# Gated cross-attention block: 308 probabilities transposed in pieces of 128, 128 and 52 in place of three of 103

### What does this kernel compute?

```python
logits = jnp.einsum('BTKGH,BSKH->BKGTS', q, k, preferred_element_type=jnp.float32)
masked = jnp.where(mem_mask[:, None, None, None, :], logits, MASK_FILL)
probs = jax.nn.softmax(masked, axis=-1).astype(x.dtype)
enc = jnp.einsum('BKGTS,BSKH->BTKGH', probs, v).reshape(B, T, NUM_HEADS, HEAD_DIM)
return jnp.einsum('BTNH,NHD->BTD', enc, out_w)
...
x = x + jnp.tanh(g_xattn[0]) * _L0_xattn_ref(_layernorm(x, axis=-1), ctx_1024, ...)
x = x + jnp.tanh(g_ffn[0]) * _L0_ffn_ref(_layernorm(x, axis=-1), ...)
x = x + jnp.tanh(g_xattn[1]) * _L1_xattn_ref(_layernorm(x, axis=-1), ctx_1024, ctx_1024, ...)
x = x + jnp.tanh(g_ffn[1]) * _L1_ffn_ref(_layernorm(x, axis=-1), ...)
```

### What was edited?

The pieces are 128, 128 and 52 columns. The third transpose reads 128 columns from column 192 on, so its rows 64 to 127 are the 52 remaining probabilities and 12 zeros. After ScalarE's copy, VectorE overwrites rows 0 to 63 of the high buffer's third piece with the low part of rows 64 to 127. The rows of the values' product are laid out alike: its third piece holds the last 52 rows twice, at row 0 and at row 64. One product of the third piece with the values' high part thus sums high x high and low x high, and a second one with their low part sums the rest. A tile has 6 + 2 = 8 products. VectorE's subtraction becomes two instructions, of 2 x 128 columns on 128 partitions and of 128 columns on 64 partitions; ScalarE gets one more small copy in kvT (twice in the program), and the cleared buffer v_pad grows from 2 x 309 to 2 x 384 columns.

```diff
-PCH = -(-LOGITS // 3)
-PPAD = 3 * PCH
+PTAIL = 64
+PPAD = 2 * P + PTAIL
...
-        v_pad = sb("v_pad", [P, 2, PPAD])
-        vo_h, vo_l = sb("vo_h", [PCH, 3, D], F32R), sb("vo_l", [PCH, 3, D], F32R)
+        v_pad = sb("v_pad", [P, 2, PPAD + PTAIL])
+        vo_h, vo_l = sb("vo_h", [P, 3, D], F32R), sb("vo_l", [P, 3, D], F32R)
...
-        pT_h, pT_l = sb("pT_h", [PCH, 2, 3, P], F32R), sb("pT_l", [PCH, 2, 3, P], F32R)
+        pT_h, pT_l = sb("pT_h", [P, 2, 3, P], F32R), sb("pT_l", [P, 2, 2, P], F32R)
...
-                    nc.scalar.activation(pT_h[:, t % 2, :, :], side_of("pT", g, t)[0:PCH, 0:3 * P].rearrange("p (k t) -> p k t", k=3),
+                    nc.scalar.activation(pT_h[:, t % 2, :, :], side_of("pT", g, t)[:, 0:3 * P].rearrange("p (k t) -> p k t", k=3),
                                          ACT.Copy).then_inc(pT_hi.sem, 1)
...
+                    tail = 2 * P - (HEADS - 1) * CTX
+                    last = nc.scalar.activation(v_pad[HEAD:, 1, PPAD:PPAD + CTX - tail], bank[HEAD:, P + tail:P + CTX], ACT.Copy)
                     last.then_inc(kvT_hi.sem, 1)
...
-                    v.tensor_tensor(pT_l[:, t % 2, :, :], side_of("pT", g, t)[0:PCH, 0:3 * P].rearrange("p (k t) -> p k t", k=3),
-                                    pT_h[:, t % 2, :, :].bitcast(F32), ALU.subtract).then_inc(pT_lo.sem, 1)
+                    bank = side_of("pT", g, t)
+                    v.tensor_tensor(pT_l[:, t % 2, :, :], bank[:, 0:2 * P].rearrange("p (k t) -> p k t", k=2),
+                                    pT_h[:, t % 2, 0:2, :].bitcast(F32), ALU.subtract)
+                    v.tensor_tensor(pT_h[0:PTAIL, t % 2, 2, :], bank[PTAIL:, 2 * P:3 * P], pT_h[PTAIL:, t % 2, 2, :].bitcast(F32),
+                                    ALU.subtract).then_inc(pT_lo.sem, 1)
...
-                            pairs = [p for p in range(2) if k * PCH < (p + 1) * PAIR and (k + 1) * PCH > p * PAIR]
+                            pairs = [p for p in range(2) if k * P < (p + 1) * PAIR and (k + 1) * P > p * PAIR]
                             for p in pairs:
-                                last = mm(bank[0:PCH, m * D:(m + 1) * D], v_pad[:, p, k * PCH:(k + 1) * PCH], out_w[:, p, :],
+                                last = mm(bank[:, m * D:(m + 1) * D], v_pad[:, p, k * P:(k + 1) * P], out_w[:, p, :],
                                           start=m == 0 and p == pairs[0], stop=p == pairs[-1])
...
                     for k in range(3):
-                        last = nc.tensor.transpose(bank[0:PCH, k * P:(k + 1) * P], probs[:, t, k * PCH:(k + 1) * PCH], ident)
+                        at = min(k * P, PPAD - P)
+                        last = nc.tensor.transpose(bank[:, k * P:(k + 1) * P], probs[:, t, at:at + P], ident)
...
-                        last = split_mm(bank[:, m * D:(m + 1) * D],
-                                        [(pT_h[:, m, k, :], pT_l[:, m, k, :], vo_h[:, k, :], vo_l[:, k, :]) for k in range(3)], start=m == 0)
+                        split_mm(bank[:, m * D:(m + 1) * D],
+                                 [(pT_h[:, m, k, :], pT_l[:, m, k, :], vo_h[:, k, :], vo_l[:, k, :]) for k in range(2)], start=m == 0, stop=False)
+                        mm(bank[:, m * D:(m + 1) * D], pT_h[:, m, 2, :], vo_h[:, 2, :])
+                        last = mm(bank[:, m * D:(m + 1) * D], pT_h[:, m, 2, :], vo_l[:, 2, :], stop=True)
```

More of the change, by code:

```diff
@@ L629, in stage @@
                         nc.scalar.activation(vo_h[:, 2 * n:2 * n + cols, :].rearrange("p k d -> p (k d)"),
-                                             side_of("vo", r, n)[0:PCH, 0:cols * D], ACT.Copy).then_inc(vo_hi.sem, 1)
+                                             side_of("vo", r, n)[:, 0:cols * D], ACT.Copy).then_inc(vo_hi.sem, 1)
                 elif kind == "kp":
@@ L793, in stage @@
                         dve.wait_ge(vo_hi.sem, vo_hi.at(r, n))
-                        v.tensor_tensor(vo_l[:, 2 * n:2 * n + cols, :].rearrange("p k d -> p (k d)"), side_of("vo", r, n)[0:PCH, 0:cols * D],
+                        v.tensor_tensor(vo_l[:, 2 * n:2 * n + cols, :].rearrange("p k d -> p (k d)"), side_of("vo", r, n)[:, 0:cols * D],
                                         vo_h[:, 2 * n:2 * n + cols, :].rearrange("p k d -> p (k d)").bitcast(F32), ALU.subtract).then_inc(vo_lo.sem, 1)
```

### Where does the old version spend its time?

How to read it: one execution, slowest core, us unless ns; L and a number is a source line. 1 busy time by engine, 2 the same in 40 slices (tenths; PEclk the granted TensorE clock), 3 DMA queues, 4 the chain that set the end, 5 groups by cost and what they waited for, 6 DMA issues and landing times.

```text
span 339.1 us, 5685 instructions
## 1 busy us (share of the span) xinstructions
PE 320.3 (94%) x2034; PEld 278.6 (82%) x2034; DVE 234.9 (69%) x525; ACT 180.8 (53%) x413; POOL 167.2 (49%) x163
## 2 busy tenths in 40 slices
PE   7689879899999999999999999999999989999994
PEld 6567767799879988889888898888978968889894
DVE  3785765996746786657965588599977595456773
ACT  3457569534996347875665455544456334334240
POOL 2623665763943475466573794325533233344352
PEclk9967999999999999999999999999999999999999
DMA  7930101100000002000121100000001000100101
GB/s 249 372 109 1 31 2 62 49 13 19 3 0 2 2 0 101 1 2 4 59 64 31 33 1 2 0 0 0 2 1 64 1 2 0 62 2 0 64 0 62
DMA packets 8920, 12.46 MB, mean 37 GB/s; under 512 B 855, under 2 KB 5668, under 8 KB 8894
## 3 DMA queue, kind: packets, MB, share of 16 engines
q1 hardware_dynamic: 8424, 11.64, 10.4%
q10 hardware_dynamic: 470, 0.47, 0.5%
HBM read 10.01 MB, written 2.10 MB: 36 GB/s over the span
## 4 chain that ended last, share of the span: by engine, by line
PE 68%; DVE 15%; ACT 8%; issue 5%; DMA 1%; POOL 1%; DVEq 1%; POOLq 0%; SPq 0%; ACTq 0%
PE side L914 23%; PE up L914 20%; PE ffn_acc L914 20%; PE side L950 3%; DVE hid L895 3%; DVE hid L893 3%; ACT probs L599 2%; DVE T_l L769 2%; DMA wide<-in_wq 1%; ACT T_h L587 1%; DVE var L755 1%; DVE st L745 1%; ACT hid L674 1%; DVE pT_l L846 1%; ACT L599 1%
## 5 line engine op out<-in xcount | busy, mean ns | idle before, releaser
L533 POOL TENSOR_TENSOR hid_l<-hid,hid_h 128x512 fp32r<-128x512 f32 x64 | 84.6, 1326 | 105.0 <-ACT hid_h L689 73.2
L689 ACT ACTIVATE hid_h<-hid 128x512 fp32r<-128x512 f32 x32 | 20.2, 631 | 44.1 <-DVE hid L895 44.1
L483 POOL TENSOR_TENSOR rstd<-var,minus_half 128x2 f32<-128x2 f32 x32 | 25.0, 781 | 28.0 <-DVE var L755 14.3
L914 PE MATMUL ffn_acc<-w_h,hid_h 128*128 128x256 f32 x128 | 37.6, 294 | 0.0
L582 ACT ACTIVATE xn<-x,shift,rstd 128x256 f32<-128x256 f32 x32 | 18.9, 599 | 35.0 <-DVE shift L760 35.0
L914 PE MATMUL ffn_acc<-wo_h,hid_h 128*128 128x256 f32 x128 | 36.3, 283 | 0.9 <-POOL hid_l L533 0.9
L914 PE MATMUL ffn_acc<-w_l,hid_h 128*128 128x256 f32 x128 | 35.8, 279 | 0.0
L914 PE MATMUL ffn_acc<-wo_h,hid_l 128*128 128x256 f32 x128 | 35.8, 279 | 0.0
L914 PE MATMUL ffn_acc<-w_h,hid_l 128*128 128x256 f32 x128 | 35.8, 279 | 0.0
L914 PE MATMUL ffn_acc<-wo_l,hid_h 128*128 128x256 f32 x128 | 35.8, 279 | 0.0
L895 DVE SCALAR_TENSOR_TENSOR hid<-r,small,hid 128x512 f32<-128x512 f32 x32 | 30.9, 965 | 1.1
(11 more groups left out here) (248 smaller groups left out, 935.5 us busy)
## 6 DMA issues: line engine op xcount, KB each, us to landing
r<-in_pieces SPq DMA_DIRECT2D x14, 256.0 KB, 2.6
out_x<-x SPq DMA_DIRECT2D x8, 256.0 KB, 2.2
x<-in_x SPq DMA_DIRECT2D x3, 512.0 KB, 8.9
hid<-in_pieces SPq DMA_DIRECT2D x3, 256.0 KB, 7.7
x<-in_x SPq DMA_DIRECT2D x2, 256.0 KB, 4.0
mask<-in_lora_b SPq DMA_DIRECT2D x1, 512.0 KB, 8.7
rope_q<-in_rope_q SPq DMA_DIRECT2D x1, 384.0 KB, 6.1
mask<-in_mask SPq DMA_DIRECT2D x1, 308.0 KB
```

What stands on the lines that cost most here:

```text
L483: nc.gpsimd.tensor_tensor(rstd[:, n, ts], var[:, n, ts], minus_half[:, ts], ALU.pow).then_inc(rstd_ok.sem, 1)
L533: nc.gpsimd.tensor_tensor(hid_l[:, s, :], hid[:, s, :], hid_h[:, s, :].bitcast(F32), ALU.subtract).then_inc(hid_lo.sem, 1)
L689: nc.scalar.activation(hid_h[:, s, :], hid[:, s, :], ACT.Copy).then_inc(hid_hi1.sem, 1)
L914: return nc.tensor.matmul(out, lhsT, rhs, start=start, stop=stop, skip_group_check=True)
```

### How long did it take before?

| | |
|---|---|
| median of 3 runs | 342.53 us (341.81 to 343.34) |
| the profiled execution's own time | 340.94 us |
| its span | 339.1 us |
| TensorE matmul (PE) busy | 320.3 us, 94% |
| TensorE weight load (PEld) busy | 278.6 us, 82% |
| VectorE (DVE) busy | 234.9 us, 69% |
| ScalarE (ACT) busy | 180.8 us, 53% |
| GpSimd (POOL) busy | 167.2 us, 49% |
| mean granted clock of TensorE | 0.985 |

### What was expected?

It took VectorE and ScalarE to bound the first two groups as often as TensorE, and TensorE almost alone from about 68 us. Sum: 342.5 - 1.9 (saved products) + 0.8 (longer waits) = 341.4 us, range 340.2 to 342.9.

### Did it help?

New time over old: 1.0064, so slower.

The changed kernel takes 343.96 us (20 runs, 342.34 to 346.04), the kernel before beside it 341.91 us (20 runs): a ratio of 1.0064, 95% interval 1.0044 to 1.0084. So it is slower, by 2.1 us between the medians and 2.2 us by the ratio. The forecast was 341.4 us. The profiled execution took 344.0 us, its span is 342.2 us for 339.1, at the same mean granted clock of 0.985.

A forecast was written before the change was run, and what follows sets the result against it.

The forecast's parts named there:

- TensorE gives back 1.9 us, all of it on the path in groups 2 and 3: Attention's value products: 16 fewer at 0.118 us save 1.9 us, fully in groups 2 and 3, elsewhere where TensorE sets pace.
- a chain of unbroken TensorE work: From about 68 us on, the chain of waits is almost unbroken TensorE work, holding all attention of the last two groups.
- 0.16 us a tile on VectorE: Low-part subtraction of the probabilities: splitting it in two adds 0.16 us a tile, 2.5 us of VectorE in all.
- Five waits grow, 0.8 us: TensorE's five waits for the subtraction, 3.2 us together, grow by about 5 x 0.16 = 0.8 us.
- The way to the other side: Later subtraction delays VectorE's following work; group 0 and 1 tiles lose 0.3 us or more: about 344.4 us; slower by >0.5%: 0.08.

### Why was the prediction wrong?

The change made the kernel slower by 2.1 us, 343.96 us beside 341.91 (ratio 1.0064, interval 1.0044 to 1.0084), where 341.4 us and a gain of 0.3% had been forecast. The forecast was 342.5 us for the kernel before, less 1.9 us for TensorE's saved products, plus 0.8 us for longer waits for VectorE. Between 56 and 246 us, where the traces can be compared, TensorE's saving was worth half its size or less, and the cost on VectorE was 2.3 us.

**The main cause** is the second subtraction's change of partitions. It reads partitions 64 to 127 between instructions that read from partition 0 on, and in no trace with it did VectorE overlap such neighbours: the second subtraction started 0.01 us behind the end of the first, where with the same partitions it started 0.08 us ahead of it. A tile's subtraction and the step to the next instruction took 0.47 us before, 0.76 us after, and 0.54 us when the second subtraction read partitions 0 to 63 with the same shape. With that one edit (it spoils the low part of the last 52 probabilities, and leaves all shapes and counts) the kernel took 342.21 us beside 341.65 us of the kernel before (ratio 1.0018, 0.9992 to 1.0044), and between 56 and 246 us its matmuls gained 2.3 us on the changed kernel's. By the ratios, 1.0064 and 1.0018, the edit is worth 1.6 us. This agrees with the Trainium skill, "VectorE: DVE Perf Modes", section "Two Vector instructions with no wait between them": an instruction whose input starts in another group of 32 partitions than the last one read is held until all earlier Vector instructions have finished.

**How this reaches the end.** About 1.0 us of it is one collision. In the last token group VectorE reached the copy of a hidden chunk (hid_h) 0.20 us after GpSimd had started a subtraction for a weight piece; before, it had come 0.09 us ahead of it. The copy then took 1.37 us for 0.41, in both traces of the changed kernel, and TensorE waited 0.89 us for the next tile's probabilities. With only GpSimd's order changed, so that the two do not meet, the copy took 0.43 us and the matmuls fell back by 0.07 us there instead of 1.03. The Trainium skill, "SBUF — State Buffer", section "Who interferes with whom", says that VectorE's copies in their two-port mode and GpSimd exclude each other for a whole instruction; the 1.37 us agree with it. Another 0.5 us comes at 169 us, where TensorE waits for the normalised rows at the end of the same stretch of VectorE work; 0.3 us comes from waits for the subtraction itself in group 1, and 0.3 in group 3 ahead of the collision. Group 2, where TensorE never waits for the subtraction, gives 0.3 us back. Sum from 56 to 246 us: 1.0 + 0.5 + 0.3 + 0.3 - 0.3 and 0.1 of small steps, 2.0 us before rounding. At 56 us the changed kernel's first trace was 0.08 us ahead of that of the kernel before, so that the stretch ahead of it adds nothing there.

**"TensorE gives back 1.9 us, all of it on the path in groups 2 and 3."** The products were sized rightly at 0.118 us each, but not their worth. With the 8 products and a single subtraction again (it leaves out the low part of the last 52 probabilities), the matmuls were 0.69 us ahead at 162 us and 0.36 us ahead at 246 us, and the median was not lower at all (342.58 for 341.65 us, ratio 1.0024, 0.9995 to 1.0052). With two subtractions, the ninth product put back cost 0.7 us over the 12 tiles behind 56 us, for a length of 1.4 us: its full length in group 2, 0.5 us, and 0.2 us in groups 1 and 3 together. So the forecast held in group 2 and failed in group 3. The step that failed was to take a chain of unbroken TensorE work as proof that shorter TensorE work shortens the program by as much: at 169 us VectorE's rows were ready just as TensorE came for them, so with one subtraction a TensorE that came sooner waited 0.22 us.

**"0.16 us a tile on VectorE."** It was right as a sum of durations (717 for 555 ns) and wrong as VectorE's time: start to start it was 0.76 for 0.47 us, 0.29 us more a tile, 16 x 0.29 = 4.6 us for 2.5. The price had been taken from durations of instructions that overlap their neighbours by 0.08 us, and the new one does not.

**"Five waits grow, 0.8 us."** The five were four waits of products, 2.4 us, and one of a weight load that ran beside one of them. The products' waits for this subtraction rose to 4.3 us in six, and the largest new one, 0.89 us, came from the copy between two tiles' subtractions, which the forecast did not look at. Nor did it count waits for later VectorE work, as the 0.5 us at 169 us.

**The way to the other side** had been named as a delay of the work behind the subtraction in VectorE's fixed order, at 344.4 us. Its direction was right, and VectorE's fixed order did carry the delay on. That its time is near the measured 343.96 us is in good part luck: it had put the loss into groups 0 and 1, and of the 2.0 us between 56 and 246 us 1.8 came in group 3, more than half of them by a collision with GpSimd. It had been given a chance of 0.08 only.

**What stays open.** Ahead of 56 us the clock's scatter hides effects of tenths of a microsecond, so the new layout's own cost there is not known. Four medians lie 0.7 to 1.3 us further above that of the kernel before than their traces say up to 246 us: those of GpSimd's order changed, in either kernel, of the single subtraction, and of the second subtraction on the same partitions. The traces of all four lost a toss of 1.1 us at 250 us, described below, that the trace of the kernel before won. Whether that is the reason was not tried. A cost of the new layout itself, of some tenths of a per cent, is therefore not excluded.

### What carries over to other kernels?

Price an instruction that is added to VectorE by the distance from start to start, and ask for each operand whether it begins on other partitions than the one before it: the break was paid at both of its sides here, 0.44 for 0.34 us and 0.32 for 0.20 us from start to start. Before counting TensorE time as gained, look at the stages where another engine's result arrives within a few tenths of a microsecond of TensorE; here 0.24 of 0.69 us saved were lost there. When an engine's fixed program is shifted by 0.3 us, look for its copies that only just got ahead of GpSimd.

### What did the runs show of the hardware?

In these traces a start a little ahead of GpSimd's was enough for a copy but not for a two-input operation. Copies that started 0.02 us (beside a GpSimd subtraction of 1.54 us) and 0.09 us ahead took 0.41 us. But VectorE's scalar_tensor_tensor on two SBUF inputs, with a start 0.05 us ahead of GpSimd's, went either way. At 250 us the kernel before won:

```profile
249.82 0.75 DVE L895 SCALAR_TENSOR_TENSOR hid<-r,small,hid 128x512 f32<-128x512 f32 x1
...
249.87 3.12 POOL L533 TENSOR_TENSOR hid_l<-hid,hid_h 128x512 fp32r<-128x512 f32 x2 [4.23 <-ACT hid_h L689]
```

GpSimd's first subtraction (the row holds two) took 1.86 us here, for 1.29 us where it won. The changed kernel in its first trace lost, with the same 0.05 us between the starts:

```profile
251.68 1.88 DVE L901 SCALAR_TENSOR_TENSOR hid<-r,small,hid 128x512 f32<-128x512 f32 x1
...
251.73 1.29 POOL L534 TENSOR_TENSOR hid_l<-hid,hid_h 128x512 fp32r<-128x512 f32 x1 [4.22 <-ACT hid_h L692]
```

It costs 1.88 - 0.75 = 1.13 us, and all of it reaches TensorE: between the matmuls at 246 and 256 us the traces that lost fall back by 1.06 to 1.13 us, and the other one that won stays level. Of the eight traces two won here, one of the kernel before and the second one of the changed kernel. The same pair meets at four later places in each trace, and VectorE won 3 of those 32. So 1.1 us of the 3.1 us between the two profiled spans is such a toss, which either kernel can win or lose. Whether the change shifts its odds, eight traces cannot say.

A later start does not always lose either. In the kernel before a copy started 0.25 us behind GpSimd's subtraction, straight behind a two-input subtraction of VectorE that had begun ahead of both:

```profile
189.57 1.55 DVE L869 TENSOR_TENSOR T_l<-wide,T_h 77x512 fp32r<-77x512 f32 x1 [0.70 <-ACT T_h L656]
191.04 0.41 DVE L887 CAST hid_h<-hid 128x512 fp32r<-128x512 f32 x1
```

```profile
190.79 1.81 POOL L515 TENSOR_TENSOR wo_l<-r,wo_h 128x512 fp32r<-128x512 f32 x1 [0.22 <-ACT wo_h L574]
```

The copy took 0.41 us and GpSimd's subtraction 1.81 us. So the order of two starts must be read together with what VectorE was doing just before.
